# Two layer normalisations in four rounds of four tiles each, the first on quarters of its input, the second in the block of the mixing

### What does this kernel compute?

```python
def _layernorm(x, axis=-1, eps=1e-05):
    m = jnp.mean(x, axis=axis, keepdims=True)
    v = jnp.var(x, axis=axis, keepdims=True)
    return (x - m) / jnp.sqrt(v + eps)

x = L0_attn_x                                   # (2, 1024, 128) float32
xn = _layernorm(x, axis=-1)
s = _L0_attn_ref(xn, ...)                       # 16 heads, softmax, projection with a bias
g = _silu(_L0_ffn_ref(xn, ...))
x = x + s * g
xn = _layernorm(x, axis=-1)
s = _L1_attn_ref(xn, ...)                       # four layers of a selective scan (Mamba)
g = _silu(_L1_ffn_ref(xn, ...))                 # 2 shared and 15 routed experts, the best 3 per token
return x + s * g
```

### What does the change do?

The first normalisation loads x in four pieces with a semaphore each, and takes statistics, variance and power of four tiles at a time; normalising starts two rounds behind the statistics, and only TensorE waits for the identity. The second normalisation is no longer a block of its own. It follows in the mixing's block, again by four tiles, with the normalisation one round behind; the addition to x moves from GpSimd to VectorE; the four turns of a round wait for its four tiles. The scan layers' first tables are loaded from the start of the mixing block; for this they lie in one area that the attention used as its `window`.

```diff
-def layer_norm(nc, whole, tag, x, xn, columns, ident, loads, ahead=(), finish=None, pads=None):
+def layer_norm(nc, whole, d, x, xn, columns, ident, ahead):
...
+            rows = d["x"].rearrange("(t p) c -> p t c", p=P)
+            for n in range(N):
+                sp.dma_start(x[:, four(n), :], rows[:, four(n), :]).then_inc(x_loaded[n], 16)
+            sp.dma_start(ident[:, :], d["ident"]).then_inc(id_loaded, 16)
             load_ahead(sp, ahead)
...
-            pool.tensor_tensor(rstd[:, :], var[:, :], power[:, :], ALU.pow).then_inc(rstd_done, 1)
+            for n in range(N):
+                pool.wait_ge(var_done, n + 1)
+                pool.tensor_tensor(rstd[:, four(n)], var[:, four(n)], power[:, four(n)], ALU.pow).then_inc(rstd_done, 1)
...
+            for n in range(N):
+                dve.wait_ge(x_loaded[n], 16)
+                for t in range(4 * n, 4 * n + 4):
+                    dve.bn_stats(stats[:, t, :], x[:, t, :]).then_inc(stats_done, 1)
+                for t in range(4 * n, 4 * n + 4):
+                    dve.wait_ge(stats_done, t + 1)
+                    dve.bn_aggr(mv[:, t, :], stats[:, t, :]).then_inc(mv_done, 1)
+                dve.wait_ge(mv_done, 4 * n + 4)
+                dve.tensor_scalar(var[:, four(n)], mv[:, four(n), 1], LN_EPS, None, ALU.add).then_inc(var_done, 1)
+                if n >= 2:
+                    normalised(n - 2)
+            for n in range(N - 2, N):
+                normalised(n)
...
-def project_and_mix(nc, whole, d, ident, o_all, x, mix_gate, w_proj, bias, loaded):
+def project_mix_normalise(nc, whole, ident, o_all, x, mix_gate, xn, columns, w_proj, bias, loaded, start_loads, pads):
...
+            for n in range(N):
+                pe.wait_ge(s["norm_done"], 4 * n + 4)
+                for t in range(4 * n, 4 * n + 4):
+                    mm = pe.transpose(pturn[:, n, t % 4 * P:(t % 4 + 1) * P], xn[:, t, :], ident[:, :])
+                mm.then_inc(s["xn_turned"], 1)
...
+            for n in range(N):
+                act.wait_ge(s["xn_turned"], n + 1)
+                act.activation(columns(n * HALF, HALF), pturn[:, n, :], ACT.Copy).then_inc(s["copied"], 1)
...
-                pool.wait_ge(s["mul_done"], n + 1)
-                pool.tensor_tensor(x[:, tt, :], x[:, tt, :], mix[:, tt, :], ALU.add).then_inc(s["x_done"], 1)
+                pool.wait_ge(s["var_done"], n + 1)
+                pool.tensor_tensor(rstd[:, tt], var[:, tt], power[:, tt], ALU.pow).then_inc(s["rstd_done"], 1)
+
+        @block.sync
+        def _(sp):
+            start_loads(sp)
...
+                dve.tensor_tensor(x[:, tt, :], x[:, tt, :], mix[:, tt, :], ALU.add).then_inc(s["x_done"], 1)
+                dve.wait_ge(s["x_done"], n + 1)
+                for t in range(4 * n, 4 * n + 4):
+                    dve.bn_stats(stats[:, t, :], x[:, t, :]).then_inc(s["stats_done"], 1)
...
             for n in range(N):
                 mixed(n)
+                if n >= 1:
+                    normalised(n - 1)
+            normalised(N - 1)
```

More of the change, by code:

```diff
@@ L1 @@
 import itertools
+import math
 from contextlib import ExitStack
@@ L60, in load_ahead @@
         sp.dma_start(dst, src).then_inc(loaded, 16)
-def layer_norm(nc, whole, tag, x, xn, columns, ident, loads, ahead=(), finish=None, pads=None):
-    loaded, stats_done, mv_done, var_done = (whole.sem(f"{tag}_{n}") for n in ("loaded", "stats_done", "mv_done", "var_done"))
-    rstd_done, norm_done, turned, copied, padded = (
-        whole.sem(f"{tag}_{n}") for n in ("rstd_done", "norm_done", "turned", "copied", "padded"))
+def layer_norm(nc, whole, d, x, xn, columns, ident, ahead):
+    N = TOK // HALF
+    x_loaded = [whole.sem(f"a_x_loaded{n}") for n in range(N)]
+    id_loaded, stats_done, mv_done, var_done, power_set = (
+        whole.sem("a_" + n) for n in ("id_loaded", "stats_done", "mv_done", "var_done", "power_set"))
+    rstd_done, norm_done, turned, copied = (whole.sem("a_" + n) for n in ("rstd_done", "norm_done", "turned", "copied"))
@@ L69, in layer_norm @@
     with ExitStack() as st:
         c = Core(nc, st)
[L71 to L76, removed]
+        stats = c.sb("a_stats", [P, TILES, 6])
+        mv = c.sb("a_mv", [P, TILES, 2])
+        var = c.sb("a_var", [P, TILES])
+        power = c.sb("a_power", [P, TILES])
@@ L77, in layer_norm @@
+        rstd = c.sb("a_rstd", [P, TILES])
+        psT = c.ps("a_psT", [P, TOK])
         block = st.enter_context(nc.Block())
+        four = lambda n: slice(4 * n, 4 * n + 4)
         @block.sync
         def _(sp):
-            for dst, src in loads:
-                sp.dma_start(dst, src).then_inc(loaded, 16)
+            rows = d["x"].rearrange("(t p) c -> p t c", p=P)
+            for n in range(N):
+                sp.dma_start(x[:, four(n), :], rows[:, four(n), :]).then_inc(x_loaded[n], 16)
+            sp.dma_start(ident[:, :], d["ident"]).then_inc(id_loaded, 16)
@@ L83, in _ @@
             load_ahead(sp, ahead)
-            if finish:
-                finish(sp)
         @block.gpsimd
         def _(pool):
[L90 to L93, removed]
-            pool.tensor_tensor(rstd[:, :], var[:, :], power[:, :], ALU.pow).then_inc(rstd_done, 1)
+            pool.memset(power[:, :], -0.5).then_inc(power_set, 1)
+            pool.wait_ge(power_set, 1)
@@ L96, in _ @@
+            for n in range(N):
+                pool.wait_ge(var_done, n + 1)
+                pool.tensor_tensor(rstd[:, four(n)], var[:, four(n)], power[:, four(n)], ALU.pow).then_inc(rstd_done, 1)
         @block.vector
         def _(dve):
[L98 to L110, removed]
+            def normalised(n):
+                dve.wait_ge(rstd_done, n + 1)
+                for t in range(4 * n, 4 * n + 4):
+                    dve.tensor_scalar(xn[:, t, :], x[:, t, :], mv[:, t, 0:1], rstd[:, t:t + 1],
+                                      ALU.subtract, ALU.mult).then_inc(norm_done, 1)
@@ L112, in _ @@
+            for n in range(N - 2, N):
+                normalised(n)
         @block.tensor
         def _(pe):
-            if loads:
-                pe.wait_ge(loaded, 16 * len(loads))
+            pe.wait_ge(id_loaded, 16)
             for t in range(TILES):
@@ L121, in _ @@
         def _(act):
-            for n in range(TOK // HALF):
+            for n in range(N):
                 act.wait_ge(turned, 4 * (n + 1))
@@ L285, in _, with attention @@
             pool.tensor_scalar(w_ffn[:, :, :], w_ffn[:, :, :], QSCALE, None, ALU.mult).then_inc(w_scaled, 1)
-def attention(nc, whole, d, v_all, tri_all, s8, parts_scr, bias_scr, o_all, columns, w_ffn, mix_gate, stored, ahead):
+def attention(nc, whole, d, v_all, tri_all, s8, parts_scr, bias_scr, o_all, columns, w_ffn, mix_gate, stored, ahead, area):
     names = ("pack_loaded", "ones_loaded", "scores_ready", "exp_done", "pv_done", "o_copied", "v_ready", "v_fixed",
@@ L307, in attention @@
         v_cur = c.sb("c_v_cur", [P, QT, HEADS_PER_GROUP, 32])
-        window = c.sb("c_window", [P, HEADS_PER_GROUP, 7 * P])
+        window = area[:, :].rearrange("p (h q) -> p h q", h=HEADS_PER_GROUP)
         tri = c.sb("c_tri", [P, P])
@@ L674, in _ @@
                 maxima(dve, g)
-def project_and_mix(nc, whole, d, ident, o_all, x, mix_gate, w_proj, bias, loaded):
-    names = ("turned", "recip", "o_read", "o_turned", "oT_copied", "proj_ready", "proj_read", "mul_done", "x_done")
+def project_mix_normalise(nc, whole, ident, o_all, x, mix_gate, xn, columns, w_proj, bias, loaded, start_loads, pads):
+    names = ("turned", "recip", "o_read", "o_turned", "oT_copied", "proj_ready", "biased", "proj_read", "x_done",
+             "stats_done", "mv_done", "var_done", "power_set", "rstd_done", "norm_done", "xn_turned", "copied", "padded")
     s = {n: whole.sem("d_" + n) for n in names}
@@ L690, in project_and_mix @@
         prow = c.ps("d_prow", [P, 2, HALF])
+        stats = c.sb("n_stats", [P, TILES, 6])
+        mv = c.sb("n_mv", [P, TILES, 2])
+        var = c.sb("n_var", [P, TILES])
+        power = c.sb("n_power", [P, TILES])
+        rstd = c.sb("n_rstd", [P, TILES])
         block = st.enter_context(nc.Block())
@@ L735, in _ @@
                 act.activation(oT[:, n * HALF:(n + 1) * HALF], pturn2[:, n % 2, :], ACT.Copy).then_inc(s["oT_copied"], 1)
+            for n in range(N):
+                act.wait_ge(s["xn_turned"], n + 1)
+                act.activation(columns(n * HALF, HALF), pturn[:, n, :], ACT.Copy).then_inc(s["copied"], 1)
         @block.gpsimd
         def _(pool):
+            pool.memset(pads, 0.0).then_inc(s["padded"], 1)
+            pool.memset(power[:, :], -0.5).then_inc(s["power_set"], 1)
+            pool.wait_ge(s["power_set"], 1)
             for n in range(N):
                 tt = slice(4 * n, 4 * n + 4)
-                pool.wait_ge(s["mul_done"], n + 1)
-                pool.tensor_tensor(x[:, tt, :], x[:, tt, :], mix[:, tt, :], ALU.add).then_inc(s["x_done"], 1)
+                pool.wait_ge(s["var_done"], n + 1)
```

(43 more changed lines are left out.)

### What does the profiler show before the change?

One profiled execution on the slowest core, in us unless ns is written; L12 is line 12 of the kernel. 1 busy time (PEld: TensorE's weight loads), 2 busy tenths in 40 slices (PEclk: granted clock), 3 DMA queues, 4 the chain that ended last, 5 costly groups with the idle time before them and its releaser, 6 DMA issues.

```text
span 1845.0 us, 22539 instructions
## 1 busy us (share of the span) xinstructions
PE 1286.1 (70%) x7296; PEld 559.4 (30%) x7296; DVE 1354.3 (73%) x1764; ACT 888.6 (48%) x910; POOL 903.3 (49%) x483
## 2 busy tenths in 40 slices
PE   4668999999999697899973553836638356383433
PEld 2233333333335355577720110202102021020101
DVE  6486777777751412133498989999898998989997
ACT  2204655655666244222355373653736547365342
POOL 4610000000000202000198979888798897988985
PEclk9898999999999799899975776957759576596756
DMA  5540201210000004200022515324153241522420
GB/s 184 131 83 19 35 16 18 33 33 1 1 2 1 25 12 158 79 17 22 30 88 84 190 72 222 114 88 171 71 221 104 86 184 71 220 78 91 184 80 12
DMA packets 56669, 153.65 MB, mean 83 GB/s; under 512 B 8901, under 2 KB 16630, under 8 KB 56294
## 3 DMA queue, kind: packets, MB, share of 16 engines
q1 hardware_dynamic: 56602, 152.80, 25.0%
HBM read 127.80 MB, written 24.77 MB: 83 GB/s over the span
## 4 chain that ended last, share of the span: by engine, by line
DVE 13%; PE 12%; ACT 9%; issue 8%; POOL 8%; DMA 1%; SPq 0%; DVEq 0%; POOLq 0%; ACTq 0%
DVE m_decay L1686 9%; PE m_aside L1385 5%; POOL xn L1610 4%; DVE early L1686 3%; ACT m_decay L1566 2%; POOL early L1610 2%; DVE m_prod L1706 1%; PE m_aside L1412 1%; PE m_aside L1420 1%; ACT L1566 1%; POOL m_soft L1626 1%; PE m_aside L1403 1%; POOL m_prod L1620 1%; PE m_y L1443 1%; PE m_y L1453 1%
## 5 line engine op out<-in xcount | busy, mean ns | idle before, releaser
L1610 POOL TENSOR_TENSOR xn<-m_du_rep,m_b_rep 128x1024 f32<-128x1024 f32 x171 | 412.5, 2426 | 234.8 <-POOLq L806 193.7
L1453 PE MATMUL m_y<-m_prod,m_ysel 128*32 128x512 f32 x1024 | 204.5, 941 | 357.9 <-DVE m_prod L1706 357.9
L1566 ACT ACTIVATE m_decay<-m_delta_rep,m_neg_a 128x1024 f32<-128x1024 f32 x256 | 284.8, 1116 | 337.3 <-DVE m_prod L1706 298.3
L628 ACT ACTIVATE c_probs<-c_pst 128x1024 f32<-128x1024 f32 x256 | 262.2, 1024 | 167.0 <-PE c_pst L517 166.9
L1686 DVE TENSOR_TENSOR_SCAN m_decay<-m_decay,xn 128x1024 f32<-128x1024 f32 x128 | 292.7, 2287 | 21.7 <-ACT m_decay L1566 18.9
L1706 DVE TENSOR_TENSOR m_prod<-m_decay,m_c_rep 128x1024 f32<-128x1024 f32 x192 | 234.8, 1223 | 32.0 <-PE m_y L1453 13.1
L657 DVE CUSTOM_DVE_ANT_0 c_junk<-c_pmax,c_window 128x512 bf16<-128x512 f32 x256 | 177.1, 692 | 100.8 <-PE c_pmax L470 92.4
L1610 POOL TENSOR_TENSOR early<-m_du_rep,m_b_rep 128x1024 f32<-128x1024 f32 x85 | 205.4, 2416 | 21.1 <-DVE m_decay L1686 16.9
L470 PE MATMUL c_pmax<-c_kpack,c_qpack 114*128 (+1 forms) x512 | 195.3, 387 | 24.2 <-DVE c_mx L657 15.5
L1039 DVE SCALAR_TENSOR_TENSOR gate<-e_py,e_gates,gate 128x128 f32<-128x128 f32 x256 | 72.1, 344 | 177.1 <-PE e_py L870 177.1
L1453 PEld LDWEIGHTS m_y<-m_prod,m_ysel 128*32 128x32 f32 x1024 | 35.6, 147 | 520.0 <-DVE m_prod L1706 395.9
(11 more groups left out here) (183 smaller groups left out, 1631.5 us busy)
## 6 DMA issues: line engine op xcount, KB each, us to landing
m_delta_rep<-delta_scr SPq DMA_DIRECT2D x64, 512.0 KB, 7.3
m_du_rep<-du_scr SPq DMA_DIRECT2D x64, 512.0 KB, 8.0
m_b_rep<-bc_scr SPq DMA_DIRECT2D x32, 512.0 KB, 5.3
m_c_rep<-bc_scr SPq DMA_DIRECT2D x32, 512.0 KB, 5.8
delta_scr<-m_delta SPq DMA_DIRECT2D x16, 512.0 KB, 2.6
du_scr<-m_soft SPq DMA_DIRECT2D x16, 512.0 KB, 2.8
c_qpack<-parts_scr SPq DMA_DIRECT2D x72, 64.0 KB
c_kpack<-parts_scr SPq DMA_DIRECT2D x72, 64.0 KB
```

What stands on the lines that cost most here:

```text
L628: act.activation(probs[:, j % 8, :], pst[:, j % 2, :], ACT.Exp).then_inc(s["exp_done"], 1)
L1453: mm = pe.matmul(y[D_PER * j:D_PER * (j + 1), cut(n)], ysel[:, :], prod[:, (QUADS * Q + j) % RING_P, cut(n)], start=False, stop=True, skip ...
L1566: act.activation(decay[:, U % 2, :], delta_rep[:, r, :], ACT.Exp, scale=neg_a[:, K // BATCH % 2, p:p + 1]).then_inc(s["exp_done"], 1)
L1610: pool.tensor_tensor(drive[U % 3], du_rep[:, r, :], b_rep[:, sg, :], ALU.mult).then_inc(s["drive_done"], 1)
```

### How fast was the old version?

| what | value |
|---|---|
| time, median of 3 runs | 1853.01 us (1848.59 to 1856.9) |
| time of the profiled execution | 1846.82 us |
| its span | 1845.0 us |
| VectorE busy | 1354.3 us (73%) |
| TensorE busy, mean granted clock | 1286.1 us (70%), 0.829 |
| first normalisation (lines 63 to 124) | from the start to 20.7 us |
| mixing (lines 677 to 760) | 589.2 to 607.3 us |
| second normalisation (lines 63 to 124 again) | 607.6 to 620.5 us |
| first multiplication by the gate (line 753, no GpSimd addition beside it) | 0.69 us |
| the other three (each beside a GpSimd addition of 1.26 us, line 742) | 1.25 to 1.26 us |

### Faster or slower?

Run time stayed within half a per cent, down by 0.35%.

| what | before | changed |
|---|---|---|
| median of 20 runs | 1856.7 us (1848.59 to 1864.36) | 1848.8 us (1843.4 to 1856.47) |
| ratio, with its 95% interval | | 0.9965 (0.9949 to 0.998), that is -6.5 us (-9.5 to -3.7) |
| profiled execution, its span | 1846.82, 1845.0 us | 1844.14, 1842.3 us |

A forecast was written before the change was run, and what follows sets the result against it. VectorE's work and a late constant bound the input, VectorE's work the mixing, and all that follows waits in full. Input 4.9 us less and mixing 2.1 less, about 7 of 1853, gave 1846 us, between 1838 and 1853.

The forecast's parts named there:

- two of its terms: The forecast's two gains: 4.9 us at the start of the projections and 2.1 us in the mixing.
- their loads start earlier: Weight loads issued earlier, forecast to free nothing, as their users wait for the stage anyway.
- The input's start: First normalisation: loading x in quarters starts VectorE earlier, so the projections begin at about 15.8 us, 4.9 us less.
- a constant that lands late: Constant the projections need, issued at 6.28 us and landing 9.5 us later, at 15.8, after the stage's 14.7.
- the power of four columns: Power in each normalisation round, taken to go by columns: 2.92/4 = 0.73 us a round.
- What follows each waits for it in full, so a shift should reach the end undiminished: Both changed stretches, input and mixing: any time saved there was to shorten the whole kernel by as much.
- The mixing: First bias addition to the router's first matmul: 19.8 us instead of 21.95, 2.1 us less.
- VectorE's work: In the mixing, VectorE carries everything: 4.55 us a round, four times, 18.2 us.
- the last turns and the copy: End of the mixing, after VectorE's rounds: 1.6 us.
- The way to slower: Fixed 2.9 us power also slowing VectorE stretches the mixing about 5 us, eats the input's gain: 1857 us; slower 0.06.

The follow-up runs named there:

- the clean pair: Kernel before with only the first normalisation in quarters, with and without an unused tile of 244 columns: 1852.72 us with it, ratio 0.9909; 1868.64 us without, ratio 0.998.
- the kernel that cut the area: Changed kernel with the shared area cut to 3340 columns, gate and scan tiles at their old addresses: 1858.68 us, ratio 0.9995 to the kernel before.

### Why the time was forecast nearly right, and what it was made of

The forecast was 1846 us, a gain of 7 from the 1853 us measured by then; measured were 1848.8 us where the kernel before takes 1856.7, a gain of 6.5 us (3.7 to 9.5). The number held, its reasons only in part: two of its terms shrank on the way and a term that it did not have came in, so that the sum still held is in part luck.

**What made the gain: in part the two normalisations, in part the addresses, which the forecast did not weigh.** The shared area of the attention's window and the scan layers' tables is 3584 columns wide where the tables need 3340, so the gate and all tiles of the scan layers moved by 976 bytes per partition. On a chip where the kernel before takes 1860.58 us, 244 unused columns alone, put into it, gave 4.5 us (0.9 to 7.8) of the changed kernel's 10.0; with the gate and the scan tiles at the same addresses, the changed kernel took 1853.15 us against 1858.06, 4.9 us less, for the two normalisations and what goes with them (the earlier loads, the attention's tiles at other places). On a chip where the kernel before takes 1871.42, with both normalisations held as they were (the first in quarters, the second in the old way), the unused columns alone took the kernel from 1868.64 to 1852.72 us (medians). Of the tables' new place the forecast counted only that their loads start earlier, at nothing; where the area puts the tiles behind it has no term in it. No run tested the earlier loads by themselves.

The traces show where the addresses act. VectorE's three products of the convolution's taps took 2.9 to 3.3 us in all seven traces at the new addresses and 7.8 to 8.0 in three of four at the old, because further multiplications of GpSimd go ahead of them. In the clean pair, one unused tile apart, that is 4.67 us a product, 14.0 in sum, where the scan layers differ by 15.0 (927.6 to 942.6 us from the first scan to the end). GpSimd's multiplications of the scan have a median of 2.35 us at the new addresses and of 2.385 to 2.416 at the old, but that is not where the time goes: the trace of before has 2.387 with short products, and its 925.1 us from the first scan to the end are as short as the changed kernel's 924.9. The Trainium skill, page "SBUF — State Buffer", section "Who interferes with whom", says that a VectorE instruction with two inputs in SBUF contends with a GpSimd instruction that reads SBUF, that the pair of ports they share is an exclusive lock, and that the order of issue decides who blocks. The waits agree with it: the product and the multiplications do block one another (3.30 us, with the two multiplications stretched to 5.63). But who started first does not tell how long the wait is: in all 33 products GpSimd's multiplication had started first, by 0.04 to 0.50 us, and the product came next or was passed over by two more (7.97); there the measurement decides. Why 976 bytes turn the order is not shown. The offset between the two engines is at most 0.10 us in ten of twelve products at the old addresses and at least 0.12 in all 21 at the new, so it may be the offset that counts and the addresses only through it; no run set the one without the other.

How much of the first measurement's 6.5 us is layout was not measured on that chip, where the kernel before is fastest (1856.7). Its two traces both have short products, and the changed kernel's lead is 2.5 us at the first scan and 2.7 at the end. Elsewhere layout was somewhat under a half (4.5 of 10.0 where before takes 1861) or most of it (where before takes 1871 to 1873 the first normalisation alone gives 3.7 to 4.3 us with intervals that reach no change, while the mixing with the new layout gives 18.7).

**The input's start: right.** Forecast was 15.8 us for the projections' first matmul instead of 20.75, bounded by a constant that lands late. It came at 16.10, and the wait for that constant ended last; in the other traces with the quartered input it came at 16.05 to 17.36. For the power of four columns 0.73 us was forecast, a quarter of the whole; 1.02 us was measured. Between 1.02 for four columns and 2.92 for sixteen lies about 0.16 us a column, so some 0.4 us would be fixed (an estimate from these two). It did not matter here, as the constant came later anyway.

**"What follows each waits for it in full, so a shift should reach the end undiminished": this step failed.** Of 4.65 us at the projections' start 1.46 were left at the attention's. Before, a scaling of 5.04 us on GpSimd ended the projections' block, at 57.93 us, and it began 2.2 us after VectorE's subtraction had ended. In the changed kernel the scaling starts 8.57 us earlier and the subtraction 1.98, so they meet: the subtraction took 4.97 us instead of 2.38, and it was then VectorE, at 55.54 us, that ended the engines' work, GpSimd being done at 49.36. With the scaling moved to ScalarE the subtraction took 2.28 us, and from the projections' start to the attention's were 37.97 us instead of 40.67; before it was 37.48. So the collision makes 2.70 of the 3.19 us that were lost. That first normalisation alone moved the whole kernel by 4.3 and 3.7 us in two pairs of timings, but both intervals reach 1.

**The mixing: right in kind, a little less in size.** Forecast were 2.1 us from the bias addition to the router's first matmul; 1.70 were measured (21.95 to 20.25), and 1.0 on average by the experts' first hidden layer. VectorE's work came out as summed, 18.14 us for 18.2; the last turns and the copy behind it took 2.11 us where 1.6 were put down. The trace of before shows the router at 4.64 us and a granted clock of 0.78, that of the changed kernel at 6.98 and 0.50, and it is tempting to charge that to the change: TensorE works only 2.2 us in 8.9 there. Filled with extra matmuls, it kept the full clock through the mixing and the router took 4.22, at 0.85. But with the old mixing the router took 6.98 in four of five traces, so it belongs to neither side.

**The way to slower** was a power of fixed 2.9 us that holds up VectorE beside it, 1857 us. The trace shows neither: in the changed mixing a power of four columns took 1.04 us, and VectorE's addition and multiplication beside it took 0.69 us each, as without it.

**What stays open.** From the attention's start to the end of its fourth group's loads, kernels with the shared area took 76.3 to 78.3 us and those with the window on its own 78.8 to 84.1, and 88.6 in the kernel that cut the area; the attention's tiles lie elsewhere in these too, and nothing tells apart what of them counts. It is also open why chips differ by 16 us for the kernel before (1856.7 to 1872.7), while the seven sets of runs of kernels at the new addresses lie between 1845.9 and 1858.1. Long products that come more often on some chips would fit; with one trace of each kernel no run shows it.

### What carries over to other kernels?

A diff that changes the size of a tile moves all tiles behind it; where VectorE and GpSimd run side by side, time that layout alone, by an unused tile in the old kernel, before crediting the instructions that changed. An earlier start does not move all engines of the next block alike (here one by 8.57 us, another by 1.98), so look which instructions will then meet and which engine will end that block. And one trace of each side is not the median: here before's profiled execution was shorter than all 20 timed ones.

### What did the runs show of the hardware?

- A VectorE product with both inputs in SBUF took 2.9 to 3.3 us or 7.8 to 8.0 us beside the same GpSimd work. At the old addresses nine of twelve were long; with tiles moved by 976 bytes per partition none of 21 was.
- VectorE's subtraction of 128x2048 took 2.28 us alone, 2.38 where a short GpSimd multiplication waited for it, and 4.97 beside a GpSimd scaling of 5.04 us.
- A GpSimd power took 1.02 us for 128x4 and 2.92 for 128x16, and VectorE's addition and multiplication of 128x512 beside one took 0.69 us each, as without it; beside a GpSimd addition of 1.26 us the multiplication took 1.26.
- The scaling of 128x1152 took 5.04 us on GpSimd and 1.15 us on ScalarE.
- TensorE's granted clock stood at 0.50 in a stretch where it worked 2.23 us in 8.90, and the 32 matmuls behind it took 6.98 us; after a stretch of unbroken work at 1.00 they took 4.22 (granted clock 0.85).
- The same kernel before had medians of 1856.7, 1860.58, 1871.42 and 1872.72 us in four sets of runs.
